# Masking a head's scores one step ahead on VectorE, and moving the query's sum and split three steps behind its rope

### What does this kernel compute?

```python
q = einsum('nhm,btm->bnth', Q, x); k = einsum('nhm,btm->bnth', K, x); v = einsum('nhm,btm->bnth', V, x)
masked = where(causal, einsum('bnqh,bnkh->bnqk', q, k), -1e10)
z = einsum('bnqk,bnkh->bnqh', softmax(masked), v)
x = layernorm(x + einsum('ma,bqa->bqm', O, z))
# cross-attention: Q and K are projected, then turned
PQ = rope(x @ Wq.T + bq); PK = rope(ctx @ Wk.T + bk)
scores = where(mask, finfo.min, PQ @ PK.T); p = softmax(scores); out = p @ V
```

### What was edited?

Within a group of four heads VectorE now masks head t + 1 in step t, after inverting head t - 1's sums and ahead of that step's items: in a step with t % 4 == 0 it masks heads t and t + 1, in one with t % 4 == 3 none. The query's sum and its split leave step 12: in the loop's bodies they stand at step 15, ahead of the copy of the next batch's x, in the last body at step 13, behind that step's row maxima. The two rope operations stay in step 12. TensorE's, ScalarE's and GpSimd's programs are the same.

```diff
--- before.py
+++ after.py
@@ -918,10 +918,6 @@
                         last = nc.vector.scalar_tensor_tensor(rot[:, n, 0:S], bank[:, n * S:(n + 1) * S], bias[:, 0:1],
                                                               rope[:, n, 0:S], ALU.add, ALU.mult)
                     last.then_inc(proj_dve, 1)
-                    dve.wait_ge(proj_dve, pl.emptied("q"))
-                    chq.link(nc.vector.tensor_tensor(rot[:, 0, 0:S], rot[:, 0, 0:S], rot[:, 1, 0:S], ALU.add))
-                    dve.wait_ge(qparts_stored, (b - 1) * 16 + 1)
-                    split_queries(nc, chq, rot, q_parts, qparts_ready)
 
             def body(pl, plan):
                 b = pl.b
@@ -929,10 +925,12 @@
                 chl = Steps(dve, dve_ln, b - 1, 2)
                 chq = Steps(dve, dve_q, b - 1, 4)
                 for t in range(H + 4 if pl.last else H):
-                    if t < H:
+                    if t < H and t % 4 == 0:
                         mask_scores(b, t)
                     if t <= H and (t >= 1 or not pl.first):
                         invert(b, t - 1)
+                    if t < H and t % 4 != 3:
+                        mask_scores(b, t + 1)
                     if pl.last:
                         for rb, i in row_units(plan, t):
                             dve.wait_ge(row_scores, rb * plan.rows + i + 1)
@@ -944,6 +942,12 @@
                         dve.wait_ge(x1_ready, b)
                         nc.vector.tensor_tensor(x1b[:, bass.ds(2 * b - 2, 2), :], x1c[:, :, :], both(bo_bc[:, :]),
                                                 ALU.add)
+                    if t == (13 if pl.last else 15) and not pl.first:
+
+                        dve.wait_ge(proj_dve, pl.emptied("q"))
+                        chq.link(nc.vector.tensor_tensor(rot[:, 0, 0:S], rot[:, 0, 0:S], rot[:, 1, 0:S], ALU.add))
+                        dve.wait_ge(qparts_stored, (b - 1) * 16 + 1)
+                        split_queries(nc, chq, rot, q_parts, qparts_ready)
                     if t == 15 and not pl.last:
 
                         dve.wait_ge(proj_ready, pl.made("v3"))
```

### Where does the old version spend its time?

One profiled execution on the slowest core, in us unless ns is written; L12 is line 12 of the kernel. 1 busy time (PEld: TensorE's weight loads), 2 busy tenths in 40 slices (PEclk: granted clock), 3 DMA queues, 4 the chain that ended last, 5 costly groups with the idle time before them and its releaser, 6 DMA issues. The chain is left out here.

```text
span 325.4 us, 7124 instructions
## 1 busy us (share of the span) xinstructions
PE 276.0 (85%) x2200; PEld 207.2 (64%) x2200; DVE 174.0 (53%) x731; ACT 162.6 (50%) x456; POOL 88.6 (27%) x196
## 2 busy tenths in 40 slices
PE   0886899999899997999969495899895999999990
PEld 0754668786677775778658485575554376776680
DVE  0664557466575667655586218375565361334256
ACT  1226587857577584676733112536554643333410
POOL 0013344435244352444522120104334100000003
PEclk9999799999999999999987879999999997999997
DMA  7900100001030110301021000840000000000002
GB/s 217 318 8 2 34 18 0 10 19 35 0 101 8 24 24 24 73 2 44 7 63 37 8 3 24 208 133 6 1 0 6 2 1 2 0 0 0 0 2 64
DMA packets 23357, 12.43 MB, mean 38 GB/s; under 512 B 7346, under 2 KB 23061, under 8 KB 23317
## 3 DMA queue, kind: packets, MB, share of 16 engines
q1 hardware_dynamic: 22066, 11.38, 13.1%
q10 hardware_dynamic: 1254, 0.60, 0.6%
HBM read 10.18 MB, written 1.70 MB: 37 GB/s over the span
## 5 line engine op out<-in xcount | busy, mean ns | idle before, releaser
L488 POOL TENSOR_TENSOR prob<-prob,rinv 128x128 f32<-128x128 f32 x64 | 25.6, 399 | 108.8 <-DVE rinv L850 108.8
L539 ACT ACTIVATE prob<-prob,nmax 128x128 f32<-128x128 f32 x64 | 25.5, 398 | 34.3 <-DVE nmax L845 34.0
L490 POOL TENSOR_TENSOR prob<-prob,rinv 128x256 f32<-128x256 f32 x64 | 39.2, 613 | 0.0
L1195 DVE SCALAR_TENSOR_TENSOR k_op<-pd,comb,k_op 128x128 f32<-128x128 f32 x64 | 18.0, 343 | 33.8 <-PE pd L1107 33.8
L629 PE MATMUL ps<-x_T,big 128*128 (+1 forms) x128 | 31.6, 386 | 3.5 <-ACT ctx_T L569 1.9
L843 DVE CUSTOM_DVE_ANT_0 prob<-pd,causal 128x128 f32<-128x128 f32 x64 | 18.3, 285 | 29.1 <-issue 15.0
L1107 PEld LDWEIGHTS pd<-k_op 128*128 128x128 f32 x256 | 29.8, 192 | 3.4 <-issue 3.3
L541 ACT ACTIVATE prob<-prob,nmax 128x256 f32<-128x256 f32 x64 | 31.7, 496 | 0.0
L1107 PE MATMUL pd<-k_op 128*128 (+1 forms) x256 | 29.9, 275 | 0.0
L629 PEld LDWEIGHTS ps<-x_T,big 128*128 128x128 f32 x128 | 22.6, 190 | 8.3 <-ACT ctx_T L569 3.2
L245 DVE TENSOR_REDUCE nmaxx<-ps 128x4 f32<-128x512 f32 x32 | 21.2, 687 | 11.3 <-PE ps L237 10.3
(11 more groups left out here) (216 smaller groups left out, 587.1 us busy)
## 6 DMA issues: line engine op xcount, KB each, us to landing
q_op<-q_parts_d SPq DMA_DIRECT2D x12, 192.0 KB
big<-in_L_ffn_w SPq DMA_DIRECT2D x4, 512.0 KB, 7.2
k_op<-k_parts_d SPq DMA_DIRECT2D x36, 32.0 KB
q_parts_d<-q_parts SPq DMA_DIRECT2D x4, 192.0 KB, 2.1
y_T<-in_L_attn_Q SPq DMA_DIRECT2D x2, 256.0 KB, 4.3
z_T<-in_L_attn_K ACTq DMA_DIRECT2D x2, 256.0 KB, 4.8
x_n<-in_x SPq DMA_DIRECT2D x2, 256.0 KB, 6.4
big<-in_L_attn_V SPq DMA_DIRECT2D x1, 512.0 KB, 7.3
```

The costliest lines, as they stand in the source:

```text
L488: nc.gpsimd.tensor_tensor(prob[:, s, 0:P], prob[:, s, 0:P], rinv[:, s, 0:1].broadcast_to((P, P)), ALU.mult)
L490: nc.gpsimd.tensor_tensor(prob[:, s, P:3 * P], prob[:, s, P:3 * P], rinv[:, s, 1:2].broadcast_to((P, S)), ALU.mult).then_inc(prob_ready, 1)
L539: nc.scalar.activation(prob[:, s, 0:P], prob[:, s, 0:P], ACT.Exp, scale=-1.0, bias=nmax[:, s, 0:1], accum_out=rsum[:, s, 0:1])
```

### How fast was the old version?

| what | before |
| --- | --- |
| time, median of three runs | 326.92 us (326.48 to 328.04) |
| the profiled execution: time, span | 327.17 us, 325.4 us |
| TensorE busy, share of the span | 276.0 us, 85% |
| VectorE, ScalarE, GpSimd busy | 174.0, 162.6, 88.6 us |
| TensorE busy in 55 to 90, 90 to 125, 125 to 160 us | 31.80, 33.49, 32.06 us of 35 each |
| VectorE busy in the same stretches | 20.74, 21.14, 22.31 us |
| TensorE busy in 160 to 195 us, granted clock there | 27.18 us, 0.80 |
| one mask of a head: its two operations | 285 and 420 ns |

### Did it help?

Faster: a run takes 2.8% less time than it did.

The changed kernel takes 318.07 us (median of four runs, 316.82 to 319.04) against 327.35 us for the kernel before (four runs, 326.48 to 328.04). The ratio is 0.9716, with a 95% interval of 0.9664 to 0.9768: faster by 2.8%, or 9.3 us. Run again beside another set of runs of the kernel before, it took 318.24 us against 326.43 us, ratio 0.976 (0.9727 to 0.9793). The prediction had 322.9 us and a range that ended at 319.5 us.

A forecast was written before the change was run, and what follows sets the result against it. TensorE was taken to set the pace in self-attention, held by VectorE's late masks: -7.1 + 2.6 - 0.5 = -5.0 us, four fifths of it -4.0 us, so 326.9 to 322.9 us, range 319.5 to 326.4 us.

The forecast's parts named there:

- the waits removed: In the four self-attention bodies, TensorE's waits for late masks, 6.3 us by transposes and 0.8 us by score matmuls, 7.1 us, go.
- The query's split: Step 12: TensorE's 1.56 us wait for head 13's mask, behind the query's sum and split, goes as these move three steps later.
- The key's split in the first body: At step 4 the late mask behind the key's split stops holding TensorE; counted with 1.93 us within the 7.1 us.
- The same group in bodies 2 to 4: The waits at the key's split, step 4 of these bodies, were to go; counted with 2.1 us within the 7.1 us.
- What was given back: PSUM copies now behind a mask cost about 0.55 us per body, plus 0.1 us at step 1: 2.6 us over four bodies.
- The discount of a fifth: Some removed wait returns as TensorE catches up with ScalarE's exponentials, so four fifths of -5.0 us are taken: -4.0 us.
- The prediction's rival: A mask waiting for its step's transpose holds VectorE and the copies behind: net 2 us or more lost, 329 us; slower 0.10.
- The last body: There the split only swaps places with three row maxima, for which TensorE waits 2.8 us in all; perhaps 0.5 us won.

### Why was the prediction wrong?

The prediction said: TensorE sets the pace in self-attention, it loses 7.1 us to late masks, the copies now behind a mask give 2.6 us back, 0.5 us is won in the last body, and a fifth of the 5.0 us returns; so 4.0 us faster, 322.9 us. The direction held, and so did the mechanism in the main: late masks did hold TensorE. Which waits cost how much was wrong, and so was the step by which a fifth returns: the kernel became 9.3 us faster in the first comparison and 8.2 us in the second.

**The main cause.** VectorE works its list in order, and TensorE waited for work that stood behind long items on that list. Two reorderings won time, each on its own. The query's sum and split, 2.0 us of VectorE work, left the place ahead of a mask and two PSUM copies that TensorE needs: with that move alone the group of steps 12 to 15 in the two loop bodies fell from 10.96 to 8.82 us, and the kernel took 323.54 us instead of 326.78 us (2.2 us less at the same granted clock). The masks left the places behind the items of a step: with that alone, in the first body only, that body fell from 37.1 to 33.8 us, 1.35 us of it a stretch of half clock, and the kernel took 324.69 us (1.8 us less at the same clock). "At the same clock" means here and below: counted from a line through 35 runs of the kernel before, on which the time falls by 1.67 us for each 0.01 of the granted clock.

**The step that failed: the size of the waits removed.** The prediction summed the rows in which TensorE waited for the mask operation, 7.1 us. By the times from one group of four heads' score matmuls to the next, 8.5 us went (2.61 us in the first group of the first body, 0.02 in its second, 0.67, 0.53 and 0.35 at the key's split in bodies 2 to 4, twice 2.14 at the query's split), and they lay in part elsewhere:

- *The first body's first group, 2.61 us, was hardly in the sum.* Of it, 1.45 us stood in the profile as a wait for the copies of the cross-attention weights, so the prediction, which summed only rows that name the mask, left it out. With head 3's mask alone moved ahead of those copies, TensorE started before the copies did (27.13 against 27.52 us) and the group fell by 1.52 us. The rest, 1.09 us, lies mostly on ScalarE's list: its exponentials stand ahead of its own PSUM copies, so a late mask delays those copies too (the copy of v there started at 25.61 us, behind a late head's exponentials, and now starts at 24.69 us). Before, TensorE waited 0.92 us for ScalarE's copy of v at the item that turns the weights; in the changed kernel this wait is gone, because ScalarE hardly waits for masks any more (34.3 us idle ahead of the exponentials before, 6.2 us after).
- *The query's split cost 2.14 us per loop body, not 1.56 us.* The transpose's wait of 1.56 us is what the profile prints. Behind it the y projection started 0.66 us after the transposes instead of 0.33 us, since its bank was emptied late by the same engine. That makes 0.33 us more with no idle time printed. Of the rest, 0.17 us lies ahead of the transposes, which came 6.59 us after their group's first score matmul and now come after 4.86 us, and 0.08 us behind the projection.
- *The key's split in the first body was counted with 1.93 us and was worth nothing.* There the changed kernel waits 0.70 us for the key's rope and 1.46 us for GpSimd's product instead; its group takes 8.58 us, and 8.60 us with the old mask order when no half clock falls in it. VectorE's inversion of a head's sums still stands behind the key's split, and GpSimd's product waits for that.
- *The same group in bodies 2 to 4* was counted with 2.1 us and won 1.55 us.

**What was given back: right in kind, a little large.** It was put at 2.6 us. The groups without a split, the fourth of the first body among them, grew by 2.0 us in all. At step 9 TensorE waits 0.62 us for the copy out of PSUM behind the mask, close to the 0.55 us foreseen (a mask holds such a copy back by 0.57 us, 110.53 to 111.10 us in the changed kernel; the 127.10 to 127.80 us that the prediction read for its 0.6 us are 0.70 us), but the loop bodies' group grew only by 0.2 us: the wait of 0.33 us for ScalarE's v copy just behind it went, again because ScalarE is no longer late.

**The discount of a fifth was wrong.** It supposed that TensorE would catch up with ScalarE's exponentials. They became earlier as well, because masks were what they waited for. So the order of work won 8.5 - 2.0 = 6.5 us in the bodies, and 6.9 us by the runs when both kernels are taken at the same granted clock. In the prediction's own terms: 4.0 us, 1.4 us more removed, 0.6 us less given back and 1.0 us not returned make 7.0 us.

**What the sum had no term for: the clock.** The means of the runs lie 8.33 us apart (318.23 us for ten runs of the changed kernel, 326.56 us for 35 of the kernel before). Of that, 1.47 us goes with TensorE's granted clock, 0.975 on the mean against 0.966. In the profile of the kernel before, 3.4 us at half clock (1.2 GHz instead of 2.4) lay in the first body behind two waits of 1.45 and 1.93 us, and cost 1.35 us. The Trainium skill says, in "TensorE: Matmul & The Clock Gate", Part 1, that the engine's recent activity releases the gate, that it passes half or full rate only, and that where it switches varies from run to run. The rows agree: all stretches are at 0.50 or 1.00 (a window between is a mixture), and with the same first body the half clock came in two profiles of three, so the two waits ahead of it don't settle it. It came in the first body in none of the five profiles in which a mask of that body had been moved ahead, though in one of them it fell in the second body. That the new order causes the better clock is likely, since it was seen in both sets of runs, but by which step isn't shown: the kernels with only one part of the change stayed between 0.966 and 0.970.

**The prediction's rival**, that a mask one step ahead holds VectorE until the same step's transpose and delays every copy behind it, did not come out: VectorE waits some 0.46 us at such places, and the group at worst grew by 0.57 us.

**The last body.** It was to win 0.5 us. From its last group of scores to the first output projection of the next stage, three profiles with its old order have 27.08, 27.05 and 27.13 us, and three with its changed order 26.38, 26.48 and 26.37 us. The 0.7 us repeats and is in line with the forecast, but whether the order or the clock won it is open: up to TensorE's wait of about 4 us at the end of that stretch the first three have 6.8 us of half clock each, the other three 3.4 us, and 3.4 us of it cost 1.35 us in the first body. With the masks ahead and the split left in step 12, the stretch took 25.08 us with no half clock in it.

**The two parts help each other.** At the same clock the masks alone are worth 2.3 us and the split's move alone 2.2 us, together 6.9 us. With the split moved to the fourth step of a group and the mask of that step's head still there, the next group grew from 8.57 to 9.28 and 8.91 us, and the last body's end by 1.1 us. With the masks ahead that step has no mask, and the split fits in. This accounts for about 2.1 of the 2.4 us; each share is read from a single profile, so it is not exact.

### What carries over to other kernels?

When an engine works its list in order, size a reordering by the time between two fixed points of the engine that sets the pace (here from one group of scores to the next), not by the waits printed for one releaser: the second delay behind a wait prints nothing, and the releaser's name may be the item ahead of the one really waited for. Follow the late result through the other engines' lists too, since their copies stand behind it. Move a long piece into the step whose short, urgent work has already been taken out; either half of such a move may win little by itself.

### What did the runs show of the hardware?

The same first body, with the same instructions in the same order, ran in two profiles with 3.4 us at half clock and in one without, a difference of 1.35 us (9.95 against 8.60 us) in one group of scores. Over 35 runs of one kernel, from 0.957 to 0.977, the time fell by 1.67 us for each 0.01 of TensorE's mean granted clock, so a comparison of kernels that differ by under 1% should name the clock beside the time.
